# One two-layer transformer block on eight cores: the same operations in another order on four engines

## The chip, the cores and the metric

The kernel runs on 8 cores of one Trainium2 chip, each with its own share of the tokens and no exchange between them. The metric is the device time in microseconds (us) of the slowest core. A profile is one execution, recorded on its slowest core.

## The reference

Tokens have 128 features. The first layer is attention without biases (16 heads of 8 features, keys and values from a context of the same length) and a gated feed-forward step that also sees the token before; the second is attention with biases and an output projection, and a mixture of eight experts with the top two weighed. In short:

```python
x = x + attention(layernorm(x), ctx, Wq, Wk, Wv)              # 64 sequences of 64 tokens
xr, xk = mu * x + (1 - mu) * x_prev                           # one mu for r, one for k; x is layernorm(x)
x = x + sigmoid(xr @ W_r) * (relu(xk @ W_k) ** 2 @ W_v)
x = x + attention(layernorm(x), ctx, Wq, bq, Wk, bk, Wv, bv) @ Wo + bo
gu = layernorm(x) @ gate_up[e] + bias                         # eight experts e
act = (clip(up, -7, 7) + 1) * min(gate, 7) * sigmoid(1.702 * gate)
x = x + sum_e w[e] * (act @ down[e] + down_bias[e])           # w: softmax of the router, top 2 kept
```

## The kernel before

Each core has 512 tokens in 4 tiles of 128 (two sequences of 64 each). Attention is cut into 8 runs: runs 0 to 3 are the tiles of the first layer, 4 to 7 those of the second. The experts work on two halves of 256 tokens, so there are 16 units (unit u is expert u % 8 of half u // 8).

Every step is a small function that waits on its semaphores and issues a few instructions on one engine. At the end (from line 930) stand four hand-written lists of calls, one for each compute engine, and an engine runs its list strictly in order. The lists alone set the order of the work; the semaphores keep each step behind what it needs. Data comes by DMAs on SyncE's queue, in a fixed order (lines 909 to 927).

The steps of an attention run i, with engine: `scores` (TensorE, L501), `find_max` (VectorE, L509), in the first layer `scale_max` (VectorE, L516: the maximum times the norm's factor), `shift` (VectorE, L526 or L530), `turn_shifted` (TensorE, L535: transpositions back into the score bank), `exponentiate` (ScalarE, L543), `mix_values` (TensorE, L561), `normalise` (VectorE, L569 and L571). The second argument of several is the half (0 or 1) of the heads. Runs use two pairs of score banks in turn, so `scores(i)` waits for the exponentials of run i-2, and all runs share one bank for the mixed values.

Layer norms run as `measure_*` (VectorE, L192 and L194), `*_factor` and `*_offset` (GpSimd, L198 to L204) and `apply_*` (ScalarE, L208). `project_keys` makes six pieces: 0 and 1 for tiles 0 and 1, 2 for tiles 2 and 3, 3 to 5 for the second layer. VectorE builds the keys of tiles 0 and 1, GpSimd those of tiles 2 and 3 (`build_keys`, L364, from ScalarE's `copy_keys`), ScalarE the second layer's (`build_second_keys`, L375). `hold_clock` (L482) is a product of zeros whose result nobody reads.

The feed-forward step of tile t is `apply_mix`, `turn_mix`, `copy_mix`, `project_mix`, `activate_mix`, `square_mix`, `mix_kv` (L659), `finish_mix`. The second layer's queries are `apply_second`, `turn_tokens`, `copy_tokens`, `project_queries`, `copy_queries` (L472); its output is `turn_attention`, `copy_attention`, `project_out`, `add_projected`.

The expert weights are split into a high part (ScalarE, `split_hi`) and a low part (GpSimd, `split_lo`, L314) in eight pieces. A unit is `gate_up_unit` (TensorE, L837 to L839, six products into one of two banks; from unit 2 it waits until the unit two before has been read), its reading by ScalarE (`drain_unit` for units 0 to 3, with the gates done in pairs by `activate_gates`; `activate_unit` for the others), `clip_unit` (GpSimd, L871), `weigh_unit` and `act_unit` (VectorE, L878 and L888) and `down_unit` (TensorE, L898). `load_silu` (L306) loads ScalarE's table for the gates ahead of the first drain. The router is `route`, `rank_logits`, `rank_experts`, `weigh_experts`, `turn_weights`, `copy_weights`, `spread_weights`.

## Time and profile before

| | before |
|---|---|
| time, median of 3 runs | 78.34 us (78.33 to 78.69) |
| the profiled execution | 78.79 us |
| its span on the slowest core | 76.9 us (cores: 76.2 to 76.9) |
| granted TensorE clock, all cores | 1.00 |
| TensorE busy | 68.3 us, 89% |
| VectorE busy | 59.8 us, 78% |
| ScalarE busy | 52.0 us, 68% |
| GpSimd busy | 43.2 us, 56% |
| DMA engines, mean | 48 GB/s, 3.67 MB |

The span runs from the first to the last instruction on the core; the rest of the execution's time lies around it. Engines are PE (TensorE), PEld (its weight loads, which overlap its products), DVE (VectorE), ACT (ScalarE), POOL (GpSimd) and SP (SyncE). A row of the timeline gives start, duration, engine, line, operation, output and inputs, sizes and how many instructions it merges; a bracket at its end is the idle time before it and what ended that.

### The profile page before, as it was taken

Reading aid. Unit: us, or ns where it says so; the run is one execution under the profiler, and the core shown is the slowest. Engines: PE = TensorE matmul, PEld = TensorE weight load, DVE = VectorE, ACT = ScalarE, POOL = GpSimd, SP = SyncE. Lnnn points to the kernel's source line nnn. Section 1 sums busy time; section 2 is a strip of 40 time slices with the busy share of each in tenths; the row PEclk is TensorE's granted clock in tenths of the full one; section 3 lists DMA queues with packets and bytes.
Section 4 is the critical chain, followed back from the end, with each engine's and each line's share of the span. In section 5 each row is a group of like instructions: output and inputs, shape, how many; then the busy total and the mean of one; then the engine's idle time right before and its main releaser. Section 6 shows DMA issues by size and latency. Waiting matters only on the chain.

```text
span 76.9 us, 2554 instructions; the slowest of 8 cores (76.2 to 76.9 us)
## 1 busy us (share of the span) xinstructions
PE 68.3 (89%) x964; PEld 55.3 (72%) x964; DVE 59.8 (78%) x191; ACT 52.0 (68%) x138; POOL 43.2 (56%) x96
## 2 busy tenths in 40 slices
PE   3999999998978798979899776998999999999960
PEld 3779594737556694546794426888999999999950
DVE  3809699999999758799978899886394596698940
ACT  3311138899999998685868647899979568748200
POOL 7500304997984187895718979105674798434300
PEclk9999999999999999999999999999999999999999
DMA  1858619500000000160000000000000000000011
GB/s 7 233 179 227 184 49 334 191 18 0 9 4 0 0 13 0 32 243 2 13 0 0 9 0 0 0 9 0 0 0 4 9 0 0 0 0 0 9 68 68
DMA packets 2204, 3.67 MB, mean 48 GB/s; under 512 B 512, under 2 KB 1680, under 8 KB 2064
## 3 DMA queue, kind: packets, MB, share of 16 engines
q1 hardware_dynamic: 2048, 3.31, 14.0%
q10 hardware_dynamic: 144, 0.20, 0.7%
q8 instruction: 8, 0.13, 0.6%
q14 instruction: 4, 0.03, 0.1%
HBM read 3.25 MB, written 0.26 MB: 46 GB/s over the span
## 4 chain that ended last, share of the span: by engine, by line
PE 54%; DVE 17%; ACT 16%; issue 5%; POOL 5%; ACTq 0%; POOLq 0%
PE score_bank L478 5%; PE o_bank L898 5%; PE d_bank L898 5%; DVE neg_max L509 4%; PE score_bank L501 4%; PE score_bank L535 4%; DVE shifted L526 3%; ACT probs_t L543 3%; PE score_bank L801 2%; ACT k_second L375 2%; PE score_bank L837 2%; PE score_bank L839 2%; PE c_bank L837 2%; PE score_bank L838 2%; PE c_bank L839 2%
## 5 line engine op out<-in xcount | busy, mean ns | idle before, releaser
L871 POOL TENSOR_SCALAR up_one<-up_one 128x256 f32<-128x256 f32 x16 | 6.6, 415 | 9.0 <-ACT up_one L859 4.5
L509 DVE TENSOR_REDUCE neg_max<-score_bank 128x8 f32<-128x512 f32 x16 | 10.3, 681 | 0.5 <-PE score_bank L501 0.5
L535 PE MATMUL score_bank<-near_sb,shifted 128*128 128x128 f32 x64 | 9.3, 276 | 0.4 <-DVE shifted L526 0.4
L543 ACT ACTIVATE probs_t<-score_bank 128x512 f32<-128x512 f32 x16 | 9.0, 600 | 0.9 <-PE score_bank L535 0.8
L535 PEld LDWEIGHTS score_bank<-near_sb,shifted 128*128 128x128 f32 x64 | 7.2, 141 | 3.1 <-DVE shifted L526 3.1
L878 DVE SCALAR_TENSOR_TENSOR silu<-silu,score_bank 128x256 f32<-128x256 f32 x16 | 6.0, 414 | 0.9 <-PE score_bank L801 0.9
L561 PEld LDWEIGHTS o_bank<-v_bd,probs_t 128*32 128x32 f32 x512 | 5.1, 110 | 2.1 <-ACT probs_t L543 1.4
L888 DVE TENSOR_TENSOR act_e<-silu,up_one 128x256 f32<-128x256 f32 x16 | 6.5, 445 | 0.0
L375 ACT ACTIVATE k_second<-d_bank,masked_bk,keys_sb 128x512 f32<-128x512 f32 x8 | 5.9, 782 | 0.1
L561 PE MATMUL o_bank<-v_bd,probs_t 128*32 128x18 f32 x512 | 5.9, 187 | 0.0
L314 POOL TENSOR_TENSOR gu_lo<-w_gate_up,gu_hi 128x256 fp32r<-128x256 f32 x8 | 5.7, 727 | 0.0
L526 DVE SCALAR_TENSOR_TENSOR shifted<-score_bank,first_rstd,neg_scaled 128x512 f32<-128x512 f32 x8 | 5.6, 733 | 0.0
L198 POOL TENSOR_TENSOR first_var_eps<-first_moments,eps 128x1 f32<-128x1 f32 x4 | 0.8, 189 | 8.0 <-DVE first_moments L194 8.0
L530 DVE TENSOR_TENSOR shifted<-score_bank,neg_max 128x512 f32<-128x512 f32 x8 | 5.2, 680 | 0.0
L837 PE MATMUL c_bank<-xm_hi,gu_hi 128*128 128x256 f32 x16 | 4.9, 307 | 0.0
L837 PE MATMUL score_bank<-xm_hi,gu_hi 128*128 128x256 f32 x16 | 4.9, 306 | 0.0
L478 PE MATMUL score_bank<-zeros 128*128 128x256 f32 x8 | 3.8, 654 | 1.2 <-DVE zeros L235 1.2
L850 ACT ACTIVATE silu<-score_bank,gate_bias 128x256 f32<-128x256 f32 x6 | 2.9, 475 | 2.9 <-PE score_bank L839 2.9
L898 PE MATMUL o_bank<-w_down,act_e 128*128 128x128 f32 x32 | 4.6, 276 | 0.0
L839 PE MATMUL score_bank<-xm_hi,gu_lo 128*128 128x256 f32 x16 | 4.5, 283 | 0.0
L838 PE MATMUL score_bank<-xm_lo,gu_hi 128*128 128x256 f32 x16 | 4.5, 282 | 0.0
L839 PE MATMUL c_bank<-xm_hi,gu_lo 128*128 128x256 f32 x16 | 4.5, 282 | 0.0
(217 smaller groups left out, 210.7 us busy)
## 6 DMA issues: line engine op xcount, KB each, us to landing
w_gate_up<-in_gate_up SPq DMA_DIRECT2D x1, 1024.0 KB, 11.8
w_down<-in_down SPq DMA_DIRECT2D x1, 512.0 KB, 4.4
w_sq<-in_squares SPq DMA_DIRECT2D x1, 448.0 KB, 7.1
far_sb<-in_far SPq DMA_DIRECT2D x1, 256.0 KB, 6.4
out<-x_sb SPq DMA_DIRECT2D x2, 128.0 KB, 1.7
early_sb<-in_early ACTq DMA_DIRECT2D x1, 192.0 KB, 3.5
near_sb<-in_near SPq DMA_DIRECT2D x1, 192.0 KB, 3.4
x_sb<-in_x_in SPq DMA_DIRECT2D x1, 192.0 KB, 6.2
```

What stands on the lines that cost most here:

```text
L375: act.activation(k_second[:, :, :, h, :], d_bank[:].rearrange("p (t b k) -> p t b k", b=2, k=SEQ), ACT.Identity, bias=masked_bk[:, h:h + 1 ...
L478: pe.matmul(score_banks[1][1][:, 0:2 * P], zeros[:, 0:P], zeros[:], start=True, stop=True)
L509: dve.tensor_reduce(neg_max[:, i, s * HALF:(s + 1) * HALF], by_score(score_banks[i % 2][s][:]), AX.X, ALU.max, negate=True).then_inc(max_d ...
L526: dve.scalar_tensor_tensor(out, scored, first_rstd[:, t:t + 1], neg_scaled[:, t, s * HALF:(s + 1) * HALF].unsqueeze(2).to_broadcast([P, HA ...
L535: mm = pe.transpose(score_banks[i % 2][s][:, n * P:(n + 1) * P], shifted[i % 2][:, s, n * P:(n + 1) * P], ident[:])
L543: act.activation(probs_t[i % 2][:, s * PAIRS:(s + 1) * PAIRS, :], score_banks[i % 2][s][:].rearrange("p (n t) -> p n t", t=P), ACT.Exp, sc ...
L561: mm = pe.matmul(o_bank[tokens, 2 * VW * n:2 * VW * (n + 1)], probs_t[i % 2][:, n, tokens], v_bd[l][:, t, tokens.start // SEQ, n, 0:2 * VW ...
L837: pe.matmul(to, gu_hi[:, w_cols], xm_hi[:, tokens], start=True, stop=False)
L839: mm = pe.matmul(to, gu_lo[:, w_cols], xm_hi[:, tokens], start=False, stop=True)
L871: pool.tensor_scalar(up_one[k][:], up_one[k][:], LIMIT + 1.0, 1.0 - LIMIT, ALU.min, ALU.max).then_inc(clipped, 1)
L888: dve.tensor_tensor(act_e[k][:], silu[:, k], up_one[k][:], ALU.mult).then_inc(act_ready, 1)
L898: mm = pe.matmul(SUM_BANKS[g][:, tokens], act_e[k][:, tokens], w_down[:, e, :], start=False, stop=last and j == HALF_TILES - 1)
```

## The change

The four lists are permuted. The set of calls on each engine is the same, no function is changed, and the DMA list is the same. Moves are mostly by one to five places; `set_more_constants`, `build_second_keys`, `mix_values(2)`, `zero_rows` and `set_down_bias` go further. The diff, indentation taken off, without its last hunk (one exchange of `weigh_unit(12)` and `act_unit(10)`):

```diff
@@ -930,25 +930,25 @@
 @block.tensor
 def _(pe):
 warm_up(pe, 4)
+project_keys(pe, 0)
 centre_queries(pe)
-project_keys(pe, 0)
+hold_clock(pe, 1)
+hold_clock(pe, 1)
 project_first_queries(pe, 0)
+hold_clock(pe, 1)
+project_keys(pe, 1)
+scores(pe, 0)
 hold_clock(pe, 1)
 hold_clock(pe, 1)
 hold_clock(pe, 1)
-hold_clock(pe, 1)
-hold_clock(pe, 1)
+project_keys(pe, 2)
 project_first_queries(pe, 1)
-project_keys(pe, 1)
-scores(pe, 0)
+project_values(pe, 0)
 project_first_queries(pe, 2)
-project_values(pe, 0)
-project_keys(pe, 2)
-hold_clock(pe, 1)
 scores(pe, 1)
 turn_shifted(pe, 0, 0)
+turn_shifted(pe, 0, 1)
 project_keys(pe, 3)
-turn_shifted(pe, 0, 1)
 project_keys(pe, 4)
 project_keys(pe, 5)
 mix_values(pe, 0)
@@ -958,15 +958,15 @@
 project_values(pe, 1)
 mix_values(pe, 1)
 scores(pe, 3)
+turn_mix(pe, 0)
 turn_shifted(pe, 2, 0)
-turn_mix(pe, 0)
 turn_shifted(pe, 2, 1)
 project_mix(pe, 0)
-mix_values(pe, 2)
 mix_kv(pe, 0)
-turn_mix(pe, 1)
 turn_shifted(pe, 3, 0)
 turn_shifted(pe, 3, 1)
+turn_mix(pe, 1)
+mix_values(pe, 2)
 project_mix(pe, 1)
 mix_values(pe, 3)
 turn_tokens(pe, 0)
@@ -978,77 +978,77 @@
 turn_tokens(pe, 1)
 project_queries(pe, 1)
 mix_kv(pe, 2)
+turn_shifted(pe, 4, 0)
+turn_shifted(pe, 4, 1)
 scores(pe, 5)
 turn_mix(pe, 3)
-turn_shifted(pe, 4, 0)
-turn_shifted(pe, 4, 1)
+mix_values(pe, 4)
 project_mix(pe, 3)
-mix_values(pe, 4)
+turn_tokens(pe, 2)
+turn_attention(pe, 0)
+turn_shifted(pe, 5, 0)
 mix_kv(pe, 3)
-turn_tokens(pe, 2)
-turn_shifted(pe, 5, 0)
-turn_attention(pe, 0)
+turn_shifted(pe, 5, 1)
 project_queries(pe, 2)
-turn_shifted(pe, 5, 1)
 project_out(pe, 0)
+mix_values(pe, 5)
 scores(pe, 6)
-mix_values(pe, 5)
 turn_tokens(pe, 3)
 turn_attention(pe, 1)
 project_queries(pe, 3)
 project_out(pe, 1)
 scores(pe, 7)
+turn_shifted(pe, 6, 0)
+turn_shifted(pe, 6, 1)
 turn_moe(pe, 0)
-turn_shifted(pe, 6, 0)
+mix_values(pe, 6)
 turn_moe(pe, 1)
-turn_shifted(pe, 6, 1)
 turn_shifted(pe, 7, 0)
+turn_shifted(pe, 7, 1)
 route(pe, 0)
-turn_shifted(pe, 7, 1)
-mix_values(pe, 6)
+turn_attention(pe, 2)
 gate_up_unit(pe, 0)
 gate_up_unit(pe, 1)
-turn_attention(pe, 2)
+project_out(pe, 2)
 mix_values(pe, 7)
-project_out(pe, 2)
 turn_weights(pe, 0)
 gate_up_unit(pe, 2)
 turn_attention(pe, 3)
 gate_up_unit(pe, 3)
+project_out(pe, 3)
 start_sums(pe, 0)
-project_out(pe, 3)
 spread_weights(pe, 0)
 spread_weights(pe, 1)
 gate_up_unit(pe, 4)
+turn_moe(pe, 2)
 gate_up_unit(pe, 5)
-turn_moe(pe, 2)
+down_unit(pe, 0)
 spread_weights(pe, 2)
-down_unit(pe, 0)
-gate_up_unit(pe, 6)
 spread_weights(pe, 3)
 turn_moe(pe, 3)
 down_unit(pe, 1)
+gate_up_unit(pe, 6)
+route(pe, 1)
 down_unit(pe, 2)
-route(pe, 1)
 gate_up_unit(pe, 7)
 gate_up_unit(pe, 8)
 down_unit(pe, 3)
+gate_up_unit(pe, 9)
 down_unit(pe, 4)
-gate_up_unit(pe, 9)
-down_unit(pe, 5)
 gate_up_unit(pe, 10)
 gate_up_unit(pe, 11)
-down_unit(pe, 6)
+down_unit(pe, 5)
+gate_up_unit(pe, 12)
 turn_weights(pe, 1)
-gate_up_unit(pe, 12)
+gate_up_unit(pe, 13)
 spread_weights(pe, 4)
 spread_weights(pe, 5)
+down_unit(pe, 6)
+down_unit(pe, 7)
 start_sums(pe, 1)
-down_unit(pe, 7)
-gate_up_unit(pe, 13)
-gate_up_unit(pe, 14)
 spread_weights(pe, 6)
 spread_weights(pe, 7)
+gate_up_unit(pe, 14)
 gate_up_unit(pe, 15)
 down_unit(pe, 8)
 down_unit(pe, 9)
@@ -1066,9 +1066,9 @@
 copy_centred(act)
 copy_first_queries(act, 0)
 copy_first_queries(act, 1)
+copy_keys(act)
 copy_first_queries(act, 2)
 place_values(act, 0)
-copy_keys(act)
 exponentiate(act, 0, 0)
 exponentiate(act, 0, 1)
 build_second_keys(act, 0)
@@ -1082,84 +1082,84 @@
 apply_mix(act, 0)
 build_second_keys(act, 5)
 copy_mix(act, 0)
-exponentiate(act, 2, 0)
-exponentiate(act, 2, 1)
 build_second_keys(act, 6)
+build_second_keys(act, 7)
 activate_mix(act, 0)
 square_mix(act, 0)
-build_second_keys(act, 7)
+exponentiate(act, 2, 0)
 apply_mix(act, 1)
+exponentiate(act, 2, 1)
 split_hi(act, 0)
-split_hi(act, 1)
 copy_mix(act, 1)
 exponentiate(act, 3, 0)
 exponentiate(act, 3, 1)
 apply_second(act, 0)
 activate_mix(act, 1)
 square_mix(act, 1)
-split_hi(act, 2)
 copy_tokens(act, 0)
 apply_mix(act, 2)
 copy_queries(act, 0)
+copy_mix(act, 2)
+split_hi(act, 1)
+split_hi(act, 2)
 split_hi(act, 3)
+apply_second(act, 1)
 split_hi(act, 4)
-copy_mix(act, 2)
-apply_second(act, 1)
 copy_tokens(act, 1)
 activate_mix(act, 2)
 square_mix(act, 2)
 copy_queries(act, 1)
+split_hi(act, 5)
 apply_mix(act, 3)
-split_hi(act, 5)
-copy_mix(act, 3)
 exponentiate(act, 4, 0)
 exponentiate(act, 4, 1)
+copy_mix(act, 3)
 apply_second(act, 2)
 activate_mix(act, 3)
 square_mix(act, 3)
+copy_attention(act, 0)
 copy_tokens(act, 2)
-copy_attention(act, 0)
-copy_queries(act, 2)
 exponentiate(act, 5, 0)
 exponentiate(act, 5, 1)
-split_hi(act, 6)
-split_hi(act, 7)
+copy_queries(act, 2)
 apply_second(act, 3)
 copy_tokens(act, 3)
 copy_attention(act, 1)
 copy_queries(act, 3)
+split_hi(act, 6)
+split_hi(act, 7)
 apply_moe(act, 0)
+exponentiate(act, 6, 0)
+exponentiate(act, 6, 1)
 copy_moe(act, 0)
-exponentiate(act, 6, 0)
 apply_moe(act, 1)
 copy_moe(act, 1)
-exponentiate(act, 6, 1)
 exponentiate(act, 7, 0)
 exponentiate(act, 7, 1)
+copy_attention(act, 2)
 raise_first(act)
 load_silu(act)
 drain_unit(act, 0)
-copy_attention(act, 2)
 drain_unit(act, 1)
 activate_gates(act, 0)
+copy_attention(act, 3)
 copy_weights(act, 0)
-copy_attention(act, 3)
 drain_unit(act, 2)
+apply_moe(act, 2)
 drain_unit(act, 3)
 activate_gates(act, 1)
-apply_moe(act, 2)
+copy_moe(act, 2)
+apply_moe(act, 3)
 activate_unit(act, 4)
-apply_moe(act, 3)
-copy_moe(act, 2)
+copy_moe(act, 3)
 activate_unit(act, 5)
-copy_moe(act, 3)
 activate_unit(act, 6)
 activate_unit(act, 7)
 activate_unit(act, 8)
 activate_unit(act, 9)
 activate_unit(act, 10)
+activate_unit(act, 11)
 copy_weights(act, 1)
-activate_unit(act, 11)
 activate_unit(act, 12)
 activate_unit(act, 13)
 activate_unit(act, 14)
@@ -1169,59 +1169,59 @@
 def _(pool):
 zero_values(pool)
 first_factor(pool, 0)
-first_factor(pool, 1)
 build_keys(pool, 2, 0)
 build_keys(pool, 2, 1)
+first_factor(pool, 1)
+first_factor(pool, 2)
 build_keys(pool, 3, 0)
 build_keys(pool, 3, 1)
-first_factor(pool, 2)
+first_factor(pool, 3)
 mix_factor(pool, 0)
 mix_offset(pool, 0)
 scale_mix_weights(pool)
-first_factor(pool, 3)
 mix_factor(pool, 1)
 mix_offset(pool, 1)
 attend_factor(pool, 0)
 attend_offset(pool, 0)
-split_lo(pool, 0)
 mix_factor(pool, 2)
 mix_offset(pool, 2)
-zero_rows(pool)
+add_bias(pool, 0)
 attend_factor(pool, 1)
 attend_offset(pool, 1)
-split_lo(pool, 1)
+zero_rows(pool)
 mix_factor(pool, 3)
 mix_offset(pool, 3)
+split_lo(pool, 0)
+split_lo(pool, 1)
 split_lo(pool, 2)
 split_lo(pool, 3)
 attend_factor(pool, 2)
+add_bias(pool, 1)
 attend_offset(pool, 2)
-add_bias(pool, 0)
-add_bias(pool, 1)
 attend_factor(pool, 3)
 attend_offset(pool, 3)
 moe_factor(pool, 0)
 split_lo(pool, 4)
+moe_offset(pool, 0)
 split_lo(pool, 5)
-moe_offset(pool, 0)
-add_bias(pool, 2)
-add_bias(pool, 3)
+split_lo(pool, 6)
+split_lo(pool, 7)
 moe_factor(pool, 1)
 moe_offset(pool, 1)
-split_lo(pool, 6)
-split_lo(pool, 7)
 moe_rest(pool, 0)
 moe_rest(pool, 1)
+add_bias(pool, 2)
 clip_unit(pool, 0)
-clip_unit(pool, 1)
+add_bias(pool, 3)
 moe_factor(pool, 2)
 moe_offset(pool, 2)
+moe_factor(pool, 3)
+moe_offset(pool, 3)
+clip_unit(pool, 1)
 clip_unit(pool, 2)
 clip_unit(pool, 3)
-moe_factor(pool, 3)
-moe_offset(pool, 3)
+clip_unit(pool, 4)
 moe_rest(pool, 2)
-clip_unit(pool, 4)
 moe_rest(pool, 3)
 clip_unit(pool, 5)
 clip_unit(pool, 6)
@@ -1240,43 +1240,44 @@
 def _(dve):
 set_constants(dve)
 zero_second_values(dve)
+measure_first(dve, 0)
 build_first_keys(dve)
-measure_first(dve, 0)
-set_more_constants(dve)
+build_more_keys(dve)
 mask_key_bias(dve)
-build_more_keys(dve)
 find_max(dve, 0, 0)
 find_max(dve, 0, 1)
 scale_max(dve, 0)
-measure_first(dve, 1)
 shift(dve, 0, 0)
 shift(dve, 0, 1)
+measure_first(dve, 1)
+measure_first(dve, 2)
 find_max(dve, 1, 0)
 find_max(dve, 1, 1)
+measure_first(dve, 3)
 scale_max(dve, 1)
-measure_first(dve, 2)
 shift(dve, 1, 0)
 normalise(dve, 0)
 shift(dve, 1, 1)
 add_attention(dve, 0)
+set_more_constants(dve)
 measure_mix(dve, 0)
 find_max(dve, 2, 0)
 find_max(dve, 2, 1)
 scale_max(dve, 2)
-measure_first(dve, 3)
 shift(dve, 2, 0)
+normalise(dve, 1)
 shift(dve, 2, 1)
-normalise(dve, 1)
+add_attention(dve, 1)
 find_max(dve, 3, 0)
 find_max(dve, 3, 1)
-add_attention(dve, 1)
+measure_mix(dve, 1)
 scale_max(dve, 3)
-measure_mix(dve, 1)
 shift(dve, 3, 0)
 shift(dve, 3, 1)
 finish_mix(dve, 0)
 measure_second(dve, 0)
 normalise(dve, 2)
+set_select(dve)
 add_attention(dve, 2)
 measure_mix(dve, 2)
 normalise(dve, 3)
@@ -1290,56 +1291,55 @@
 shift(dve, 4, 1)
 finish_mix(dve, 2)
 measure_second(dve, 2)
-set_biases(dve)
 find_max(dve, 5, 0)
 find_max(dve, 5, 1)
+normalise(dve, 4)
 shift(dve, 5, 0)
 shift(dve, 5, 1)
-normalise(dve, 4)
 finish_mix(dve, 3)
-set_select(dve)
 measure_second(dve, 3)
 add_projected(dve, 0)
 measure_moe(dve, 0)
+normalise(dve, 5)
+set_biases(dve)
 find_max(dve, 6, 0)
-normalise(dve, 5)
 find_max(dve, 6, 1)
+add_projected(dve, 1)
 shift(dve, 6, 0)
-add_projected(dve, 1)
+shift(dve, 6, 1)
 measure_moe(dve, 1)
-shift(dve, 6, 1)
 find_max(dve, 7, 0)
 find_max(dve, 7, 1)
 shift(dve, 7, 0)
 shift(dve, 7, 1)
-set_down_bias(dve)
+normalise(dve, 6)
 rank_logits(dve, 0)
-normalise(dve, 6)
 rank_experts(dve, 0)
 weigh_experts(dve, 0)
 normalise(dve, 7)
 add_projected(dve, 2)
 measure_moe(dve, 2)
+set_down_bias(dve)
 add_projected(dve, 3)
+measure_moe(dve, 3)
 weigh_unit(dve, 0)
-measure_moe(dve, 3)
+act_unit(dve, 0)
 weigh_unit(dve, 1)
-act_unit(dve, 0)
-act_unit(dve, 1)
 weigh_unit(dve, 2)
 weigh_unit(dve, 3)
+act_unit(dve, 1)
+act_unit(dve, 2)
+act_unit(dve, 3)
 weigh_unit(dve, 4)
-act_unit(dve, 2)
 rank_logits(dve, 1)
-act_unit(dve, 3)
+rank_experts(dve, 1)
 act_unit(dve, 4)
 weigh_unit(dve, 5)
 weigh_unit(dve, 6)
+weigh_unit(dve, 7)
 act_unit(dve, 5)
 act_unit(dve, 6)
-rank_experts(dve, 1)
 weigh_experts(dve, 1)
-weigh_unit(dve, 7)
 act_unit(dve, 7)
 weigh_unit(dve, 8)
 weigh_unit(dve, 9)
```

## Rows read from the trace of the kernel before

**Rows 1.** The page, part 1: busy us (share of the span) and instructions of each engine.

```profile
PE 68.3 (89%) x964; PEld 55.3 (72%) x964; DVE 59.8 (78%) x191; ACT 52.0 (68%) x138; POOL 43.2 (56%) x96
```

**Rows 2.** Busy us in stretches: PE, PEld, DVE, ACT, POOL, granted clock, DMA share, GB/s.

```profile
20.00:30.00 10.00, 8.57 (x177) 6.13 (x169) 8.39 (x26) 9.50 (x28) 6.71 (x18) 1.00 0.02 5
...
40.00:50.00 10.00, 8.34 (x180) 5.55 (x179) 8.68 (x24) 7.47 (x21) 7.43 (x17) 1.00 0.01 2
...
60.00:70.00 10.00, 10.00 (x87) 9.98 (x87) 7.95 (x32) 6.60 (x18) 6.62 (x11) 1.00 0.00 0
```

**Rows 3.** Timeline, 0 to 12 us: start, us, engine, line, operation, tiles, count, idle.

```profile
5.17 0.63 PE L337 MATMUL o_bank<-keys_sb 128*128 128x128 f32 x2
...
6.32 1.79 PE L482 MATMUL score_bank<-zeros 128*128 128x128 f32 x10
...
8.17 0.39 PE L337 MATMUL o_bank<-near_sb,keys_sb 128*128 128x128 f32 x2
...
9.80 1.28 DVE L509 TENSOR_REDUCE neg_max<-score_bank 128x8 f32<-128x512 f32 x2
...
11.12 0.23 DVE L516 SCALAR_TENSOR_TENSOR neg_scaled<-neg_max,first_rstd,zeros 128x16 f32<-128x16 f32 x1
...
11.27 0.29 DVE L192 BATCH_NORM_STATS2 first_stats<-x_sb 128x6 f32<-128x128 f32 x1
...
11.69 0.72 DVE L526 SCALAR_TENSOR_TENSOR shifted<-score_bank,first_rstd,neg_scaled 128x512 f32<-128x512 f32 x1
```

**Rows 4.** Timeline, 12 to 20 us: GpSimd, VectorE and ScalarE around the second maximum.

```profile
13.29 4.04 POOL L364 TENSOR_TENSOR k_first<-keys,keys_sb 128x512 f32<-128x512 f32 x4 [0.61 <-ACT keys L358]
...
14.30 1.06 DVE L516 SCALAR_TENSOR_TENSOR neg_scaled<-neg_max,first_rstd,zeros 128x16 f32<-128x16 f32 x1
...
14.88 2.79 ACT L375 ACTIVATE k_second<-d_bank,masked_bk,keys_sb 128x512 f32<-128x512 f32 x4
...
15.70 0.72 DVE L526 SCALAR_TENSOR_TENSOR shifted<-score_bank,first_rstd,neg_scaled 128x512 f32<-128x512 f32 x1
...
18.31 0.60 ACT L543 ACTIVATE probs_t<-score_bank 128x512 f32<-128x512 f32 x1 [0.16 <-PE score_bank L535]
```

**Rows 5.** Line 516 of the kernel: duration in ns, least, median and greatest.

```profile
L516 DVE SCALAR_TENSOR_TENSOR neg_scaled<-neg_max,first_rstd,zeros x4: 228/234/1065, 11.1 to 23.3; 128x16 f32<-128x16 f32 x4
```

**Rows 6.** Timeline, 30 to 40 us.

```profile
30.58 1.09 PE L501 MATMUL score_bank<-k_second,q_second 64*64 64x512 f32 x8
...
34.21 1.09 PE L501 MATMUL score_bank<-k_second,q_second 64*64 64x512 f32 x8
...
36.03 1.09 ACT L543 ACTIVATE probs_t<-score_bank 128x512 f32<-128x512 f32 x2
...
37.16 0.49 ACT L208 ACTIVATE xn<-x_sb,attend_shift_by,attend_rstd 128x128 f32<-128x128 f32 x1
...
39.72 0.37 ACT L472 ACTIVATE q_second<-c_bank,keys_sb 128x128 f32<-128x128 f32 x1
```

**Rows 7.** Timeline, 40 to 50 us.

```profile
40.27 1.09 PE L501 MATMUL score_bank<-k_second,q_second 64*64 64x512 f32 x8
...
41.29 0.74 PE L561 MATMUL o_bank<-v_bd,probs_t 128*32 128x18 f32 x64
...
43.92 1.09 PE L501 MATMUL score_bank<-k_second,q_second 64*64 64x512 f32 x8
...
44.36 0.29 DVE L192 BATCH_NORM_STATS2 moe_stats<-x_sb 128x6 f32<-128x128 f32 x1
...
49.62 1.28 ACT L306 ACT_TABLE_LOAD   x1
```

**Rows 8.** Timeline, 50 to 62 us: the first drained unit and gate/up unit 2.

```profile
51.02 0.46 ACT L858 ACTIVATE silu<-c_bank,gate_bias 128x256 f32<-128x256 f32 x1
...
52.61 0.36 PE L837 MATMUL c_bank<-xm_hi,gu_hi 128*128 128x256 f32 x1
```

**Rows 9.** Timeline, 62 to 77 us: the last eight down units.

```profile
70.51 3.73 PE L898 MATMUL d_bank<-w_down,act_e 128*128 128x128 f32 x32
```

2 lines of the change are left out of this document (1 added, 1 removed).

## The prediction

> **What bounds the kernel now.** I read the busy shares first, then the busy time in stretches of ten microseconds, then the timeline stretch by stretch beside the chain that ended last. TensorE is busy for 89% of the span and no other engine above 78% [rows 1]. The stretches say more than that mean. From 20 to 30 us ScalarE is busy 9.50 of 10 us while TensorE is at 8.57; from 40 to 50 us nobody is above 8.7, so that stretch is bound by chains of short steps between engines; from 60 to 70 us TensorE is busy for all 10.00 [rows 2]. So there are four stages: a head (to 12 us) bound by VectorE's first keys and maxima, a stretch (12 to 30) bound by ScalarE's queue, a middle (30 to 51) bound by hand-overs, and an end in which TensorE is the bound. An order can save only where a wait stands ahead of the step that is late; where an engine is full, an order moves nothing.
>
> **How I cost it.** No instruction is added or removed. I walked the new lists by hand: each step starts when its engine's previous step has let go and its semaphores have come, with durations from the rows. What counts at each stage is how many microseconds the late step comes earlier (minus) or later (plus) than its row of before. Times marked "new" are such sums, estimates from rows.
>
> **Head: VectorE gains about 0.8 us.** Keys piece 0 now goes ahead of the centring product, which takes 0.42 us less of waiting [rows 3], and the first statistics move into the time in which VectorE waits for it. Before, the first maximum starts at 9.80, behind the second key build. In the new order three clock-holding calls instead of five stand ahead of the second key product, so that it ends near 7.9 (it starts at 8.17 before, and ends 0.39 later), the build ends at 9.2, the tiny key-bias step follows, and the maximum starts at new 9.30. Two maxima (1.28) and the scaling (0.23) give 10.85. The statistics that stood ahead of the first shift (11.27 to 11.69, 0.42) have moved behind it: the shift starts at new 10.92 instead of 11.69, that is -0.77 [rows 3]. The cost of fewer holding products is bounded by the same rows: they are the only work between the queries and the second keys, the granted clock is 1.00 in every stretch [rows 2], and there are still six such calls; I take zero.
>
> **What is left of it at ScalarE.** Values and the third query piece now come behind three more holding calls and the far keys: the second scores end at new 12.5, and VectorE has two statistics (0.84) to do before the second maximum, new 13.05. ScalarE copies keys and queries earlier but the values (four copies, to new 13.5) still stand ahead of the first exponentials. Its long run of four second-layer key builds starts at new 14.61 instead of 14.88, -0.27 [rows 4]. Then comes the exponential of run 1, second half: it needs both shifts of run 1, and these need the scaling of the second maximum.
>
> **One step decides the head.** Here the trace shows something that a count of durations hides. The scaling (128x16) takes 228 to 234 ns except once: 1065 ns [rows 5]. That one starts at 14.30, and GpSimd is then in its four key builds, 1.01 us each from 13.29, so that the second begins at 14.30 and the scaling ends as that build does [rows 4]. In the new order the far keys reach GpSimd at 10.94; it makes two builds (to 12.96), two norm factors (0.85 each) and starts the third build at new 14.70. VectorE comes to its scaling at new 14.67: 13.05 + two maxima + one more statistics. That is a tie. If VectorE is first, shift 1 starts at 14.98 (15.70 before) and the late exponential at 17.85 instead of 18.31, -0.46. If GpSimd is first, the scaling ends at 15.76 and the exponential starts at 18.44, +0.13 [rows 4]. The rows can't separate the two, so the sum takes the middle, -0.16, and keeps both ends.
>
> The Trainium skill ("SBUF — State Buffer", section "SBUF: two separate sides") has the rule that fits: a VectorE operation with two SBUF inputs and a GpSimd operation share a port pair, whoever starts first holds it for its whole instruction, and the other blocks fully. By that rule, the trace agrees: 1065 against 230 ns, and the end falls on the end of the build. A count without the rule would give -0.46 for the head and nothing else.
>
> **12 to 30 us: carried on unchanged.** ScalarE is full, so moving key builds 6 and 7 and the exponentials of run 2 against each other changes who waits, not when the queue ends. My walk brings the scores of run 4 (second layer's first) at new 30.11 from 30.58 [rows 6] in the unblocked case, the -0.46 carried on; it has the same offset in the feed-forward steps. The constants that move on VectorE (about 0.1 us a piece) lie in waits. GpSimd's zeroing of rows now stands behind the second attention norm: the down-bias and down-weight DMAs on SyncE's queue, which wait for it, leave near 31.6 instead of 29.9, and their first readers are beyond 50 us: nothing.
>
> **Middle: it gives back 0.45 us.** Three placements are late ones. (a) Both transpositions of run 4 now stand ahead of the scores of run 5. They wait for shifts that end at new 33.8, so these scores start at 34.56 instead of 34.21 [rows 6]: +0.35 although all before it was 0.46 early. In return the exponentials of run 4 start at 34.5 instead of 36.03, 1.5 early [rows 6], but nobody late waits for them. (b) GpSimd's four low-part splits now stand together ahead of the third attention norm, which is applied at new 37.8 instead of 37.16, +0.64 [rows 6]. (c) ScalarE copies the queries of tile 2 behind both exponentials of run 5: new 40.5 instead of 39.72, +0.78; the scores of run 6 therefore start at 41.26 instead of 40.27, +1.0 [rows 6, 7]. Half of it comes back: the values of run 5 are mixed ahead of these scores (new 40.6 against 41.29), so attention 1 and its projection are ready in time, the splits of parts 6 and 7 no longer stand ahead of the fourth norm, and the scores of run 7 start at new 43.9, against 43.92 before [rows 7]. Net at this point: zero where the head had -0.46, so the middle costs +0.45 (bounds: 0, if the early exponentials and mixes bring as much as (a) to (c) cost; +0.8, the largest single lateness, if nothing comes back).
>
> **Entry into the experts: +0.13 us.** Behind the scores of run 7 VectorE now makes both shifts of run 6 before the statistics of the second expert norm, new 45.45 instead of 44.36 [rows 7], and ScalarE splits parts 6 and 7 ahead of the first norm. Routing ends 0.75 late, and the table load for the gates (1.28 us) starts at 50.35 instead of 49.62, the first drain at 51.75 instead of 51.02, +0.73 [rows 7, 8]. What covers most of it: before, TensorE got to gate/up unit 2 only at 52.61, behind a projection and the turned weights, when drain 0 had long ended [rows 8]. In the new order unit 2 waits for drain 0, near 52.65. The second drains are late as well (fifth unit +0.2), and by unit 7 my walk has TensorE 0.13 behind. Bounds: 0.06 and the whole 0.73.
>
> **End: zero.** The same set of products is left for TensorE and it is full [rows 2]; the eight last down units run back to back (3.73 us) [rows 9], and VectorE's last product is ready 0.4 us ahead of its unit in my walk. If that cover went, VectorE's queue of eight weighings and products would show, at 0.4 us each.
>
> **Sum.** -0.16 + 0.45 + 0.13 = +0.42 us. The profiled execution took 78.79 us (76.9 of span and 1.9 around it), so its counterpart would take 79.2; it lay 0.45 above the median of 78.34, so the median goes to 78.8.
>
> **Rivals.**
> - *The middle doesn't pay (faster).* VectorE wins the tie, and (a) to (c) only delay steps that have slack, because the exponentials of runs 4 and 5 are early. Then -0.46 stays and the entry gives +0.06: 77.9. For it: the middle has idle time on every engine [rows 2]. Against it: (c) lies straight on the scores, and these were in the chain that ended last.
> - *The late drains decide (slower).* The entry costs its full 0.73 because TensorE's units 4 to 6 each wait for a drain: -0.16 + 0.45 + 0.73 = +1.0: 79.4. It decides from the point at which the gates' drain comes more than about 0.7 us behind its row of before; with GpSimd first at the tie it is 79.7.
> - *The order does nothing.* The head's -0.46 and the middle's +0.45 cancel and the entry is absorbed: 78.3 to 78.5.
>
> **How the numbers follow.** Forecast (both outcomes of the tie, 78.5 to 79.1): 0.42. Faster rival: 0.20. Late drains: 0.20. Nothing: 0.18. A measurement of this kernel tells about 0.5% (0.39 us) from no change. Faster than 77.95: 0.21. Within: the third rival and the lower part of the forecast, 0.33. Slower than 78.73: 0.46. The range takes the forecast and most of both sides: 77.8 to 79.6.
>
> **What the new profile would show.** Right: first maximum near 9.3; a scaling of either 0.23 or about 1 us near 14.7; scores of run 4 near 30.1 or 30.7, of run 5 near 34.6 to 35.2; queries of tile 2 copied behind the exponentials of run 5; scores of run 7 near 43.9 to 44.5; table load near 50.4 to 51; TensorE without a gap beyond 60. Wrong: scores of run 7 well before 43.5 (then the middle paid nothing), or TensorE waiting for drained units beyond 58 (then the entry is dearer than I have it).

## The result and the profile after

Over 20 runs of each the changed kernel takes 78.38 us against 78.64 us (medians); the ratio is 0.9969, with a 95% interval of 0.9958 to 0.9979, so it is 0.24 us faster (0.0031 of 78.64). The forecast was 0.42 us slower, with a range of 77.8 to 79.6. The time lies in the range, the sign is wrong. The profiled execution took 78.33 us, with a span of 76.5 (78.79 and 76.9 before). What failed is worked out in the part on why the prediction was wrong: the sum averaged the two outcomes of a tie in the head, and it charged the entry into the experts with a delay that did not come.

The page of the changed kernel, part 1, and its busy time in the stretches of [rows 2]:

```profile
PE 67.7 (89%) x964; PEld 55.0 (72%) x964; DVE 60.2 (79%) x191; ACT 51.6 (67%) x138; POOL 43.5 (57%) x96
```

```profile
20.00:30.00 10.00, 7.87 (x174) 6.49 (x178) 8.45 (x27) 9.03 (x27) 4.53 (x12) 1.00 0.02 5
...
40.00:50.00 10.00, 8.75 (x184) 6.22 (x185) 8.35 (x29) 6.74 (x20) 7.08 (x16) 1.00 0.01 2
...
60.00:70.00 10.00, 10.00 (x87) 9.93 (x86) 7.48 (x30) 6.26 (x17) 6.08 (x9) 1.00 0.00 0
```

TensorE's share is the same 89% as in [rows 1]. ScalarE has lost some of its load from 20 to 30 us (9.03 against 9.50), the middle still has no full engine, and the end is as full as before.

The head, to set beside [rows 3, 4] (timeline of the changed kernel):

```profile
7.18 0.39 PE L337 MATMUL o_bank<-near_sb,keys_sb 128*128 128x128 f32 x2
...
8.95 1.28 DVE L509 TENSOR_REDUCE neg_max<-score_bank 128x8 f32<-128x512 f32 x2
...
10.27 0.24 DVE L516 SCALAR_TENSOR_TENSOR neg_scaled<-neg_max,first_rstd,zeros 128x16 f32<-128x16 f32 x1
...
10.54 1.41 DVE L526 SCALAR_TENSOR_TENSOR shifted<-score_bank,first_rstd,neg_scaled 128x512 f32<-128x512 f32 x2
```

```profile
14.27 0.21 DVE L516 SCALAR_TENSOR_TENSOR neg_scaled<-neg_max,first_rstd,zeros 128x16 f32<-128x16 f32 x1
14.40 2.04 POOL L364 TENSOR_TENSOR k_first<-keys,keys_sb 128x512 f32<-128x512 f32 x2
...
14.52 0.75 DVE L526 SCALAR_TENSOR_TENSOR shifted<-score_bank,first_rstd,neg_scaled 128x512 f32<-128x512 f32 x1
...
17.07 1.09 ACT L543 ACTIVATE probs_t<-score_bank 128x512 f32<-128x512 f32 x2
```

The second key product starts at 7.18 (8.17 before), the first maximum at 8.95 (9.80), the first shift at 10.54 (11.69). Then the tie: VectorE is at its scaling at 14.27 and GpSimd starts its third build at 14.40. VectorE won by 0.13 us, the scaling took 0.21 instead of 1.06 us, and the exponentials of run 1 run as one piece from 17.07 to 18.16; before, the second half started at 18.31 and ended at 18.91. All eight cores agree on the tie: before, that scaling takes 1.06 or 1.07 us on every core, after 0.21 or 0.22 on every core.

The middle and the entry, beside [rows 6 to 9]:

```profile
29.67 1.09 PE L501 MATMUL score_bank<-k_second,q_second 64*64 64x512 f32 x8
```

```profile
34.30 1.09 PE L501 MATMUL score_bank<-k_second,q_second 64*64 64x512 f32 x8
...
37.25 0.49 ACT L208 ACTIVATE xn<-x_sb,attend_shift_by,attend_rstd 128x128 f32<-128x128 f32 x1 [1.13 <-POOL attend_shift_by L204]
...
39.86 0.36 ACT L472 ACTIVATE q_second<-c_bank,keys_sb 128x128 f32<-128x128 f32 x1
...
40.68 1.09 PE L501 MATMUL score_bank<-k_second,q_second 64*64 64x512 f32 x8
```

```profile
43.57 1.09 PE L501 MATMUL score_bank<-k_second,q_second 64*64 64x512 f32 x8 [0.19 <-ACT q_second L472]
...
44.82 0.28 DVE L192 BATCH_NORM_STATS2 moe_stats<-x_sb 128x6 f32<-128x128 f32 x1
...
49.71 1.28 ACT L306 ACT_TABLE_LOAD   x1
...
51.99 0.38 PE L837 MATMUL c_bank<-xm_hi,gu_hi 128*128 128x256 f32 x1 [0.30 <-ACT up_one L859]
```

```profile
70.06 3.73 PE L898 MATMUL d_bank<-w_down,act_e 128*128 128x128 f32 x32
```

| step (start, us) | before | after | after minus before | my walk, tie won | after minus before, from the first maximum | my walk, from the first maximum |
|---|---|---|---|---|---|---|
| scores of run 4 | 30.58 | 29.67 | -0.91 | -0.47 | -0.06 | +0.03 |
| scores of run 5 | 34.21 | 34.30 | +0.09 | +0.35 | +0.94 | +0.85 |
| third attention norm applied | 37.16 | 37.25 | +0.09 | +0.64 | +0.94 | +1.14 |
| queries of tile 2 copied | 39.72 | 39.86 | +0.14 | +0.78 | +0.99 | +1.28 |
| scores of run 6 | 40.27 | 40.68 | +0.41 | +0.99 | +1.26 | +1.49 |
| scores of run 7 | 43.92 | 43.57 | -0.35 | -0.02 | +0.50 | +0.48 |
| statistics of the second expert norm | 44.36 | 44.82 | +0.46 | +1.09 | +1.31 | +1.59 |
| table load for the gates | 49.62 | 49.71 | +0.09 | +0.73 | +0.94 | +1.23 |
| gate/up unit 2 | 52.61 | 51.99 | -0.62 | +0.04 | +0.23 | +0.54 |
| last eight down units | 70.51 | 70.06 | -0.45 | +0.12 | +0.40 | +0.62 |

The last two columns subtract on each page the start of its own first maximum (9.80 before, 8.95 after, 9.30 in my walk). My walk gives no start for the last row; +0.12 is its sum with the tie won.

The pattern is the one forecast (a head that is early, a middle that gives much of it back, late scores of run 6), but the column of my walk lies 0.3 to 0.7 us too late all along. Counted from the first maximum, the walk meets the scores of run 7 within 0.02 us, has the steps of the middle ahead of them up to 0.3 too late, and is 0.3 too late again from the statistics of the second expert norm on. Unit 2 does wait for the first drain as forecast, 0.30 us, and it starts 2.28 us behind the table load, where I had 2.30.

Part of that offset is between cores, not between kernels. The first maximum on the earliest and the latest core of either execution (timelines of before on cores 7 and 1, then of after on cores 3 and 7):

```profile
9.13 1.28 DVE L509 TENSOR_REDUCE neg_max<-score_bank 128x8 f32<-128x512 f32 x2
```

```profile
9.80 1.28 DVE L509 TENSOR_REDUCE neg_max<-score_bank 128x8 f32<-128x512 f32 x2
```

```profile
8.36 1.28 DVE L509 TENSOR_REDUCE neg_max<-score_bank 128x8 f32<-128x512 f32 x2
```

```profile
9.03 1.28 DVE L509 TENSOR_REDUCE neg_max<-score_bank 128x8 f32<-128x512 f32 x2
```

One list of instructions starts its first maximum up to 0.67 us apart on different cores. The row that I started from, 9.80, is the latest core of its execution; the median of its eight cores is 9.48, and of the changed kernel 8.94. So the gain at the first maximum is 0.53 by medians, 0.77 from latest core to latest core (9.80 against 9.03) and 0.85 by the two pages, and the page of before overstates by some 0.3 us how early everything behind it comes.

Behind the first maximum the cores hardly differ. From its start to the end of the core's span it is 67.0 to 67.1 us on all eight cores before, and 67.4 to 67.5 on all eight after (span of each core less the start of its first maximum; spans are known to 0.1). So in these two executions the change made the first maximum earlier and everything behind it 0.4 us longer. This stretch serves below as a second measure beside the time. It leaves out the start, which differs from core to core and from one execution to the next, and of each kernel it is the median of the eight cores of one execution.

### The profile page after: what moved, and what is told of

It reads as the page before. It is cut to its first block, busy times and chain, and to the rows that moved or that the text cites. A ratio compares the mean times of both kernels' runs of the same rounds, so it can differ in the third digit from the quotient of the medians.

```text
span 76.5 us, 2554 instructions; the slowest of 8 cores (75.8 to 76.5 us)
## 1 busy us (share of the span) xinstructions
PE 67.7 (89%) x964; PEld 55.0 (72%) x964; DVE 60.2 (79%) x191; ACT 51.6 (67%) x138; POOL 43.5 (57%) x96
## 4 chain that ended last, share of the span: by engine, by line
PE 56%; ACT 19%; POOL 10%; issue 6%; DVE 5%; ACTq 0%
ACT k_second L375 6%; PE score_bank L478 5%; PE o_bank L898 5%; PE d_bank L898 5%; PE score_bank L535 4%; POOL gu_lo L314 4%; ACT v_bd L399 4%; ACT probs_t L543 3%; PE score_bank L501 3%; PE score_bank L801 3%; PE o_bank L561 3%; PE score_bank L482 3%; PE c_bank L837 3%; PE score_bank L837 3%; POOL attend_rstd L200 2%
## 5 line engine op out<-in xcount | busy, mean ns | idle before, releaser
L535 PE MATMUL score_bank<-near_sb,shifted 128*128 128x128 f32 x64 | 8.7, 276 | 0.0
L888 DVE TENSOR_TENSOR act_e<-silu,up_one 128x256 f32<-128x256 f32 x16 | 7.0, 475 | 0.0
L364 POOL TENSOR_TENSOR k_first<-keys,keys_sb 128x512 f32<-128x512 f32 x4 | 4.1, 1042 | 4.9 <-ACT keys L358 4.9
L501 PE MATMUL score_bank<-k_second,q_second 64*64 64x512 f32 x32 | 4.4, 615 | 0.2 <-ACT q_second L472 0.2
L838 PE MATMUL c_bank<-xm_lo,gu_hi 128*128 128x256 f32 x16 | 4.5, 282 | 0.0
```

Of the source, the lines that this page charges most:

```text
L535: mm = pe.transpose(score_banks[i % 2][s][:, n * P:(n + 1) * P], shifted[i % 2][:, s, n * P:(n + 1) * P], ident[:])
L838: pe.matmul(to, gu_hi[:, w_cols], xm_lo[:, tokens], start=False, stop=False)
L888: dve.tensor_tensor(act_e[k][:], silu[:, k], up_one[k][:], ALU.mult).then_inc(act_ready, 1)
```

## The experiments

All ratios are to the kernel before; 0.001 is 0.08 us. "The stretch" is that from the first maximum to the end of the span: 67.1 us before, 67.5 in the changed kernel. For the first four runs I cut the lists of all engines in three, at points where both kernels have made the same calls: the head, the middle, and the experts' part. The later runs move or drop a few calls each.

**1. Changed head, all else as before.** The four lists are those of the change up to here, and those of before behind it:

```diff
 project_keys(pe, 5)        # TensorE: changed list to here
 copy_mix(act, 0)           # ScalarE
 mix_offset(pool, 1)        # GpSimd
 shift(dve, 2, 0)           # VectorE
```

> The four lists are the changed ones up to the sixth key product on TensorE, the first feed-forward copy on ScalarE, the second feed-forward offset on GpSimd and the first shift of run 2 on VectorE; behind that they are those of before. Theory (the head is 0.77 us early at the last exponential of run 1 and all later work hangs on it): this alone takes 0.6 to 0.8 us off the kernel before, ratio 0.990 to 0.992, and the scores of run 7 start near 43.2 against 43.92. Rival (the head's gain is swallowed by the middle's own chains, and what is gained in all comes from the later lists): within 0.2 us of before, ratio 0.998 to 1.001.

Measured: 0.9937, 0.9915 to 0.9959, that is -0.50 us.

```profile
43.19 1.09 PE L501 MATMUL score_bank<-k_second,q_second 64*64 64x512 f32 x8
...
48.88 1.28 ACT L306 ACT_TABLE_LOAD   x1
```

Both rows are 0.73 to 0.74 us ahead of [rows 7], and the exponentials of run 1 end 0.71 earlier: nothing behind the head eats its gain. The time moved by 0.50, less than the page says and 0.1 less than the theory's least, for the offset between cores just shown; the profiled execution of before was also 0.15 us above its median. The stretch is 67.1 us, as before. So all that the head gains, it gains by its first maximum; the won tie, worth 0.45 us of the stretch in run 6, makes good what else comes later in the new head. The rival falls.

**2. Head of before, the changed middle and experts.**

```diff
 project_keys(pe, 5)        # the same cuts; before up to here, the change behind
```

> The head of before with the changed lists behind it. Theory (middle +0.42, entry and end -0.10): 0.3 us slower than before, ratio 1.004; the scores of run 7 near 44.3. Rival (the gain comes from the later lists): 0.2 us or more faster than before, ratio 0.997 or less.

Measured: 1.0057, 1.0035 to 1.0080: +0.45 us. With the first run this adds up: -0.50 + 0.45 = -0.05 against -0.24 measured, within the intervals. The stretch says the same: 67.5 us, 0.4 longer than before. All of the gain is in the head.

**3. The changed kernel with the middle of before.**

```diff
 scores(pe, 7)              # TensorE: the old list from the head's cut to here
 split_hi(act, 7)           # ScalarE (with the queries of tile 3)
 split_lo(pool, 5)          # GpSimd
 measure_moe(dve, 1)        # VectorE (with the last shift of run 6)
```

> The changed kernel with the middle of before (from the head's cut to the scores of run 7 on TensorE, the last splits on ScalarE, the splits 4 and 5 on GpSimd, the last shift of run 6 and the second expert statistics on VectorE). Theory (the middle costs 0.42): 0.4 us faster than the changed kernel, 0.65 faster than before, ratio 0.991 to 0.993. Rival (the new middle fits the new head, and the losses I saw in it are made up elsewhere): the same as the changed kernel or slower, ratio 0.997 or more.

Measured: 0.9932, 0.9911 to 0.9953: the new middle costs 0.29 us (0.9969 against 0.9932). Expected was 0.42, and the stretch gives 0.4 (67.1 against 67.5), within the uncertainty of the time (about 0.2 either way). Since this version differs from run 1 only in the experts' part, that part gains 0.04 us behind the old middle, which is nothing; the stretches too differ by no more than 0.1.

**4. The changed kernel with the experts' part of before.**

```diff
 scores(pe, 7)              # the old list behind the cuts of run 3
-turn_shifted(pe, 6, 0)
-turn_shifted(pe, 6, 1)
 turn_moe(pe, 0)
-mix_values(pe, 6)
+turn_shifted(pe, 6, 0)
 turn_moe(pe, 1)
+turn_shifted(pe, 6, 1)
 ...
```

> The changed head and middle with the experts' part of before. Theory (entry and end are worth -0.10 together): 0.1 us slower than the changed kernel, ratio to before 0.998. Rival as forecast (the entry costs 0.13 or more): 0.1 to 0.3 us faster than the changed kernel, ratio 0.993 to 0.996.

Measured: 1.023, 1.0199 to 1.0260: 1.8 us slower than before, far from both. The windows of its slowest core show what happened (columns as in [rows 2]), and the list of cores how wide it was:

```profile
44.00:47.00 3.00, 1.19 (x14) 0.56 (x6) 2.97 (x8) 1.84 (x5) 2.02 (x5) 1.00 0.00 0
47.00:49.00 2.00, 2.00 (x12) 2.00 (x13) 1.77 (x4) 1.28 (x4) 1.69 (x4) 0.62 0.00 0
49.00:50.00 1.00, 1.00 (x7) 0.97 (x6) 0.38 (x3) 0.35 (x1) 0.00 (x0) 0.50 0.00 0
50.00:51.00 1.00, 1.00 (x60) 0.70 (x61) 0.14 (x1) 0.59 (x2) 0.00 (x0) 0.55 0.00 0
51.00:52.00 1.00, 1.00 (x35) 0.96 (x24) 0.66 (x4) 0.98 (x3) 0.00 (x0) 1.00 0.00 0
```

```profile
core 1: 78.4 us, clock 0.977
core 2: 77.0 us, clock 1.000
```

The first two windows on core 2 of the same execution:

```profile
44.00:47.00 3.00, 1.19 (x14) 0.57 (x6) 2.96 (x8) 1.83 (x5) 2.01 (x5) 1.00 0.00 0
47.00:49.00 2.00, 2.00 (x21) 1.83 (x25) 1.90 (x6) 1.52 (x4) 1.68 (x4) 1.00 0.00 0
```

From 44 to 47 us TensorE is busy for 1.19 of 3 us: it stands at the second expert transposition, which waits 1.81 us for the norm whose statistics the changed middle has put behind both shifts. Right after that the granted clock is 0.62, then 0.50 and 0.55, the lower of its two levels (1.2 GHz) for most of 4 us, on four of the eight cores (0, 1 and 3 of one die, 6 of the other). The other four stay at 1.00, though core 2 has the same 1.19 of 3 us: the gap goes before the fall, but doesn't bring it every time. In the eight executions of this kernel it came on one to five cores, not always the same ones. The cores on which it came set the time: their stretch is 69.4 to 69.6 us, that of the others 68.2 to 68.3. In the changed kernel both transpositions and the mixed values of run 6 stand ahead of that expert transposition, TensorE is busy for 2.37 us from 44 to 47, and the clock stays at 1.00. So the experts' part has to be judged together with the middle: worth next to nothing behind the old one, needed behind the new one.

**5. The same with the gap filled** by eight products of zeros:

```diff
+fill(pe, 8)                # zeros into an unused quarter of c_bank
 turn_moe(pe, 1)
```

> The version with the changed head and middle and the experts' order of before (ratio 1.023), with eight products of zeros for TensorE in the gap ahead of the second expert transposition, into a part of a bank that nobody uses then. Theory (its loss is the granted clock that fell to 0.50 to 0.62 from 47 to 51 us behind a stretch of 3 us with TensorE busy for 1.19): all cores keep 1.00 and the time falls to 78.3 to 78.8, ratio 0.996 to 1.002. Rival (the order itself makes the wait): at most 0.3 us better, ratio above 1.018.

Measured: 1.0069, 1.0043 to 1.0095. All cores are at 1.00 again, and 1.27 us come back (1.0230 to 1.0069), so the clock was most of the loss. But it is not at the level of the changed kernel: 0.79 us (1.0069 against 0.9969) are left. They are the order itself: the stretch is 68.3 us, that of the four cores of run 4 that kept their clock, and 0.8 above the changed kernel's. Which wait inside the experts' part makes them up was not followed. My theory was right on the clock and too low by 0.4 us on the rest.

**6. The tie given to GpSimd.**

```diff
 build_keys(pool, 2, 0)
+first_factor(pool, 1)
 build_keys(pool, 2, 1)
-first_factor(pool, 1)
-first_factor(pool, 2)
 build_keys(pool, 3, 0)
+first_factor(pool, 2)
 build_keys(pool, 3, 1)
```

> The changed kernel with GpSimd's head reordered: the norm factor of tile 1 one place earlier and that of tile 2 one place later, so that GpSimd is inside its key builds without a pause when VectorE comes to the scaling of run 1. Theory (the share of the gain that I split in two hangs on who comes first): the scaling takes about 1 us instead of 0.21, shift 1 starts 0.8 to 1.0 later than 14.52, the last exponential of run 1 near 18.1 to 18.4, and the time is 0.3 to 0.7 us above the changed kernel, ratio to before 1.001 to 1.006. Rival (GpSimd's builds are not what held it): the scaling stays at 0.2 us and the ratio at 0.997.

Measured: 1.0034, 1.0008 to 1.0059. Nothing but GpSimd's order differs from the changed kernel.

```profile
13.09 2.04 POOL L364 TENSOR_TENSOR k_first<-keys,keys_sb 128x512 f32<-128x512 f32 x2
...
14.13 1.04 DVE L516 SCALAR_TENSOR_TENSOR neg_scaled<-neg_max,first_rstd,zeros 128x16 f32<-128x16 f32 x1
...
15.20 0.75 DVE L526 SCALAR_TENSOR_TENSOR shifted<-score_bank,first_rstd,neg_scaled 128x512 f32<-128x512 f32 x1
```

GpSimd runs two builds from 13.09 to 15.13, VectorE comes at 14.13, as the second begins, and gets its scaling done at 15.17, as it ends; shift 1 starts at 15.20 instead of 14.52, though this core's first maximum was 0.14 earlier (8.81). All eight cores show 1.04 or 1.05 us. This one step is worth 0.0065, or 0.51 us (0.45 by the stretch, 67.9), more than the whole gain of the change.

**7. Before, with statistics in the shadow of the held scaling.**

```diff
+measure_first(dve, 2)
 scale_max(dve, 1)
-measure_first(dve, 2)
```

> The kernel before with one step moved: the statistics of tile 2 stand ahead of the scaling of run 1 instead of behind it. In the kernel before the scaling is held until GpSimd's build ends, so the statistics (0.4 us) would run in its shadow. Theory: the scaling starts 0.4 later, ends at the same time, shift 1 starts 0.4 earlier, and since ScalarE's queue is the limit behind it only 0.1 to 0.3 us of it reach the end: ratio 0.996 to 0.999. Rival (the scaling would then miss a gap and wait for the next build): no gain or a loss, ratio 1.000 or more.

Measured: 0.9973, 0.9956 to 0.9989. One moved call brings 0.21 us (0.3 by the stretch, 66.8), about as much as the whole change with its 206 changed lines. The scaling arrives later, so it is held for less (771 ns) and the statistics are already made:

```profile
L516 DVE SCALAR_TENSOR_TENSOR neg_scaled<-neg_max,first_rstd,zeros x4: 231/240/771, 10.8 to 22.7; 128x16 f32<-128x16 f32 x4
```

**8. Without the three products of zeros ahead of the far keys** (changed head and experts, old middle).

```diff
 scores(pe, 0)
-hold_clock(pe, 1)
-hold_clock(pe, 1)
-hold_clock(pe, 1)
 project_keys(pe, 2)
```

> The changed head and experts with the middle of before, and without the three products of zeros between the scores of run 0 and the far keys. Theory (ScalarE's queue is what limits the head now, and it starts with the values): the far keys and values come 0.66 earlier, the first value copy starts near 11.1, the last exponential of run 1 0.2 to 0.4 earlier; ratio to before 0.988 to 0.990. Rival (these products buy clock, or the far data has not landed): a stretch with granted clock below 1.00, or the same time, ratio 0.993 or more.

Measured: 1.0055, 1.0034 to 1.0076, against 0.9932 with them: 0.97 us slower for 0.66 us of work taken away. The stretch says the same, 68.0 against 67.1.

```profile
10.09 2.04 POOL L364 TENSOR_TENSOR k_first<-keys,keys_sb 128x512 f32<-128x512 f32 x2 [4.77 <-ACT keys L358]
...
10.20 0.97 DVE L516 SCALAR_TENSOR_TENSOR neg_scaled<-neg_max,first_rstd,zeros 128x16 f32<-128x16 f32 x1
...
11.01 1.62 ACT L399 COPY v_bd<-e_bank 64x256 f32<-64x256 f32 x4
```

The same rows on core 1 of this execution:

```profile
9.82 0.23 DVE L516 SCALAR_TENSOR_TENSOR neg_scaled<-neg_max,first_rstd,zeros 128x16 f32<-128x16 f32 x1
...
10.01 2.04 POOL L364 TENSOR_TENSOR k_first<-keys,keys_sb 128x512 f32<-128x512 f32 x2 [4.16 <-ACT keys L358]
```

Counted from each core's first maximum the values start 0.66 earlier than in run 3 (11.01 less 8.88, against 11.77 less 8.98), as expected. But GpSimd's first build starts at 10.09, 0.11 us ahead of the scaling of run 0, and now both scalings are held (0.97 and 0.82 us). The granted clock is 1.00 throughout. Core 1 is the control inside the same execution: there VectorE came first, by 0.19 us, its first scaling took 0.23 (its second was held like the others', 0.84), and its stretch is 67.4 us against 68.0 to 68.1 on the seven cores that lost. So the products of zeros did not buy clock here; they kept GpSimd out of VectorE's way.

**9. The same, with the far keys copied one step later.**

```diff
-copy_keys(act)
 copy_first_queries(act, 2)
+copy_keys(act)
```

> The version without the three products of zeros (ratio 1.0055), with one more step moved: ScalarE copies the far keys behind the third piece of queries, so GpSimd's first build starts near 11.2, behind the first scaling (10.2), instead of at 10.09. Theory (the loss of the version without them was two scalings held by GpSimd's builds, 0.97 and 0.82 us; its values came earlier as expected): both scalings take 0.2 us again, the values still start 0.4 earlier than in the changed kernel (near 11.3), the last exponential of run 1 near 17.2, ratio to before 0.988 to 0.991. Rival (the products of zeros were needed for TensorE's rate, or the values' start doesn't matter): ratio 0.993 or more with both scalings short.

Measured: 0.9918, 0.9892 to 0.9945. 

```profile
10.41 0.23 DVE L516 SCALAR_TENSOR_TENSOR neg_scaled<-neg_max,first_rstd,zeros 128x16 f32<-128x16 f32 x1
...
11.48 1.62 ACT L399 COPY v_bd<-e_bank 64x256 f32<-64x256 f32 x4
11.74 2.05 POOL L364 TENSOR_TENSOR k_first<-keys,keys_sb 128x512 f32<-128x512 f32 x2 [5.64 <-ACT keys L358]
...
14.67 0.23 DVE L516 SCALAR_TENSOR_TENSOR neg_scaled<-neg_max,first_rstd,zeros 128x16 f32<-128x16 f32 x1 [0.18 <-POOL first_rstd L200]
```

Both scalings take 0.23 us, GpSimd starts at 11.74, and 1.1 us come back from one moved call. It is the fastest version measured, 0.65 us faster than before and a little short of the theory, though its interval overlaps those of runs 1 and 3. The same edits with the old experts' part, which I tried for the size of the entry, gave:

> The kernel before with the changed head, without the three products of zeros ahead of the far keys and with the far keys copied behind the third piece of queries. Expected as its sister with the changed experts' part (0.9918): 0.991 to 0.993. If the two expert parts differ by more than 0.3 us here, the entry has a size of its own after all.

Measured: 0.9958, 0.9925 to 0.9991, with single times from 77.89 to 80.62; the profiled one took 79.52 with a span of only 76.2, so its excess lies outside the span. By the times it doesn't tell the two experts' parts apart, nor whether taking the zeros away gains anything over run 1 (0.9937). The stretch bounds both: 67.1 here, 67.0 with the changed experts' part, 67.1 in runs 1 and 3. Neither is worth more than about 0.1 us of it.

**10. Statistics of tile 3 moved out of the way as well.**

```diff
-measure_first(dve, 3)
 scale_max(dve, 1)
 ...
 set_more_constants(dve)
+measure_first(dve, 3)
```

> As the previous one, and the statistics of tile 3 stand behind the constants instead of ahead of the scaling of run 1. Theory (VectorE's path to the shifts of run 1 is the other limit of the head): the scaling starts near 13.85 and finds GpSimd in short norm steps, so everything behind it comes up to 0.4 earlier: ratio 0.984 to 0.989. Rivals: it lands inside a build again and takes up to 1 us (then no gain or a loss, 0.990 to 0.995), or ScalarE is the limit by then (the same as the previous one within 0.1 us).

Measured: 0.9987, 0.9965 to 1.0008: worse than run 9 by 0.5 us, by 0.3 in the stretch (67.3). Neither the theory nor a rival.

```profile
12.15 2.04 POOL L364 TENSOR_TENSOR k_first<-keys,keys_sb 128x512 f32<-128x512 f32 x2 [5.88 <-ACT keys L358]
...
15.08 0.23 DVE L516 SCALAR_TENSOR_TENSOR neg_scaled<-neg_max,first_rstd,zeros 128x16 f32<-128x16 f32 x1 [0.59 <-POOL first_rstd L200]
...
18.54 0.19 POOL L198 TENSOR_TENSOR first_var_eps<-first_moments,eps 128x1 f32<-128x1 f32 x1 [0.77 <-DVE first_moments L194]
```

There was nothing to gain: the scaling waits 0.59 us for its norm factor, which GpSimd makes behind its two builds, and it starts 5.58 us behind the first maximum (15.08 less 9.50), to the hundredth where it was in run 9 (14.67 less 9.09). The statistics had stood in that wait and cost nothing. In their new place they stand ahead of the maxima of run 2, which come 0.38 later so counted (18.77 less 9.50, against 17.98 less 9.09), and GpSimd waits 0.77 us for them with all its later norm steps behind.

**11. The middle's placements (a) and (c), undone one at a time.** For (a):

```diff
-turn_shifted(pe, 4, 0)
-turn_shifted(pe, 4, 1)
 scores(pe, 5)
 turn_mix(pe, 3)
+turn_shifted(pe, 4, 0)
+turn_shifted(pe, 4, 1)
+project_mix(pe, 3)
 mix_values(pe, 4)
-project_mix(pe, 3)
 ...
+copy_mix(act, 3)
 exponentiate(act, 4, 0)
 exponentiate(act, 4, 1)
-copy_mix(act, 3)
 ...
-normalise(dve, 4)
 shift(dve, 5, 0)
 shift(dve, 5, 1)
+normalise(dve, 4)
```

> The changed kernel with placement (a) undone: scores of run 5 and the fourth mix transposition ahead of the transpositions of run 4, the products of mix 3 ahead of the mixed values of run 4, and their neighbours on ScalarE and VectorE as before. Theory (of the middle's cost of 0.29 us this placement, which delays the scores by 0.35 in my walk, is the largest part): 0.1 to 0.3 us faster than the changed kernel, ratio to before 0.993 to 0.996. Rival (the cost sits in the queries of tile 2 or in the splits): ratio 0.997.

Measured: 1.0008, 0.9989 to 1.0028. For (c):

```diff
+project_queries(pe, 2)
 turn_shifted(pe, 5, 1)
-project_queries(pe, 2)
 project_out(pe, 0)
+scores(pe, 6)
 mix_values(pe, 5)
-scores(pe, 6)
 ...
+copy_queries(act, 2)
 exponentiate(act, 5, 0)
 exponentiate(act, 5, 1)
-copy_queries(act, 2)
```

> The changed kernel with placement (c) undone: the queries of tile 2 are projected and copied ahead of the second half of run 5, and the scores of run 6 stand ahead of the mixed values of run 5. Theory as forecast (these scores come 0.4 late, but half or more comes back before the scores of run 7): scores of run 6 near 39.9, of run 7 unchanged or 0.1 earlier, ratio 0.996 to 0.998. Rival (this is where the middle's 0.29 sits): ratio 0.993 to 0.994.

Measured: 1.0087, 1.0066 to 1.0107. Undoing what I had called losses makes the kernel slower, by 0.3 and 0.9 us; both theories and both rivals miss. The stretch confirms only the second: 68.1 us with (c) undone, 0.6 more than the changed kernel, but 67.5 with (a) undone, the same. So that undoing (a) costs anything is not shown, only that it gains nothing. The second one shows why, first the changed kernel, then this run:

```profile
40.01 0.74 PE L561 MATMUL o_bank<-v_bd,probs_t 128*32 128x18 f32 x64 [0.24 <-ACT probs_t L543]
...
41.84 1.29 DVE L509 TENSOR_REDUCE neg_max<-score_bank 128x8 f32<-128x512 f32 x2 [0.30 <-PE score_bank L501]
```

```profile
40.55 1.09 PE L501 MATMUL score_bank<-k_second,q_second 64*64 64x512 f32 x8
...
41.56 0.74 PE L561 MATMUL o_bank<-v_bd,probs_t 128*32 128x18 f32 x64
...
43.47 1.28 DVE L509 TENSOR_REDUCE neg_max<-score_bank 128x8 f32<-128x512 f32 x2
```

The scores of run 6 do start earlier, at 40.55, though this core began its first maximum 0.6 us later than that of the changed kernel's page. But the mixed values of run 5 come at 41.56 instead of 40.01, and VectorE's list has their normalisation ahead of the maxima of run 6, so these start at 43.47 instead of 41.84, 1.0 us later when each is counted from its first maximum. TensorE's placement and VectorE's order belong together.

**12. The middle divided, and (b) alone.** First and second part of the old middle, cut at the scores of run 4:

```diff
 scores(pe, 4)              # TensorE
 apply_second(act, 1)       # ScalarE, and split 4
 attend_offset(pool, 2)     # GpSimd
 shift(dve, 4, 1)           # VectorE
```

> The changed kernel with the first part of the old middle: on TensorE to the scores of run 4, on ScalarE to split 4 and the second norm of tile 1, on GpSimd to the third attention offset (so placement (b), the splits ahead of that norm, is undone here), on VectorE to the last shift of run 4. Theory after the runs so far (undoing (a) or (c) alone made it slower, so the middle's cost of 0.29 us sits in what is left: the exponentials of run 2 held back behind two key builds, or the splits): ratio to before 0.993 to 0.995. Rival (the old middle is only good as a whole, its parts fit each other): 0.997 or more.

Measured: 0.9961, 0.9942 to 0.9980, a gain of 0.06 us over the changed kernel that the intervals don't separate (0.1 by the stretch, 67.3). It lies between theory and rival.

> The changed kernel with the second part of the old middle, from there to the scores of run 7 and their neighbours: (a) and (c) undone on all engines together. Theory (cost sits in the first part): 0.997 or more. Rival (it sits in (a) and (c) as I forecast, but only undone together): 0.993 to 0.995.

Measured: 1.0023, 1.0004 to 1.0042. With (a) and (c) undone together and on all engines it is still slower than the changed kernel, by 0.4 us (0.5 by the stretch, 67.9), as the theory had it. But the two halves don't add up: 0.06 gained and 0.42 lost, where both together gain 0.29. The old second part is only good behind the old first part, so the middle's cost can't be laid on single placements. Last, only GpSimd's list of the middle as before:

```diff
+split_lo(pool, 0)
 mix_factor(pool, 2)
 mix_offset(pool, 2)
-add_bias(pool, 0)
+zero_rows(pool)
 attend_factor(pool, 1)
 attend_offset(pool, 1)
-zero_rows(pool)
+split_lo(pool, 1)
 mix_factor(pool, 3)
 mix_offset(pool, 3)
-split_lo(pool, 0)
-split_lo(pool, 1)
 split_lo(pool, 2)
 split_lo(pool, 3)
 attend_factor(pool, 2)
-add_bias(pool, 1)
 attend_offset(pool, 2)
+add_bias(pool, 0)
+add_bias(pool, 1)
 ...
-moe_offset(pool, 0)
 split_lo(pool, 5)
+moe_offset(pool, 0)
```

> The changed kernel with only GpSimd's list of the middle as before: splits 1 to 3 spread among the norm steps (b), zeroing earlier. Theory (the third attention norm comes 0.09 late by the profile, although the head is 0.9 early at the scores of run 4, and everything up to the scores of run 6 hangs on it): 0.994 to 0.996. Rival (other waits stand behind it): 0.997.

Measured: 0.9945, 0.9922 to 0.9968.

```profile
36.15 0.49 ACT L208 ACTIVATE xn<-x_sb,attend_shift_by,attend_rstd 128x128 f32<-128x128 f32 x1 [0.19 <-POOL attend_shift_by L204]
```

```profile
43.27 1.09 PE L501 MATMUL score_bank<-k_second,q_second 64*64 64x512 f32 x8 [0.19 <-ACT q_second L472]
```

Its page is that of a core which starts like the changed kernel's (first maximum at 8.96 and 8.95), so the rows can be set side by side: the third attention norm is applied 1.10 us earlier (36.15 against 37.25) and the scores of run 7 start 0.30 earlier (43.27 against 43.57). The stretch is 67.1 us, 0.3 below the changed kernel's. The times agree in sign, with 0.0024 or 0.19 us, but the two intervals overlap. So GpSimd's order, with the splits of (b) and the biases and the zeroing beside them, carries most of the middle's cost behind the new lists of the other engines: 0.3 of 0.4 us by the stretch, 0.19 of 0.29 by the times. Together with the old first part of the other engines' lists, its first part brought only 0.1.

## Why the prediction was wrong

*Head, the term that failed first.* The mechanism was right and was named as the one step that decides the head: the scaling of run 1 is held while GpSimd builds. The price was right too: with the tie won -0.46 forecast, -0.50 measured for the head alone; GpSimd first against VectorE first 0.59 forecast, 0.51 measured. The step that failed is the choice to take the middle of the two, -0.16. A tie is either won or lost, and it was won on all eight cores. That is 0.34 us of the miss of 0.66 (-0.24 against +0.42). The margin was 0.13 us, with both engines 0.3 to 0.4 us ahead of my walk by the same cause, the earlier second keys. That VectorE stood first in my walk at all, at 14.67 against 14.70, was luck: 13.05 with two maxima (1.28) and one more statistics (0.42) is 14.75, which would have put VectorE second. These steps took 1.59 us (12.68 to 14.27), less than their sum.

*The tie alone doesn't explain the sign.* With it won, my sum would still have been +0.12, slower. By the times of runs 1 and 3 the rest of the miss is 0.16 in the middle and 0.17 in the entry. Those terms are differences of such runs, and each is uncertain by about 0.2.

*Start of the head.* I had the first maximum at 9.30; it came at 8.95. I worked from a row that belongs to the latest core of its execution, at 9.80. Forecast was a gain of 0.50 there; it was 0.53 by medians and 0.77 between the latest cores, and the latest core sets the time. So the gain by two pages (0.75 at the end of the exponentials of run 1, 0.73 all through run 1 of the experiments) is larger than what the times give (0.50), and how much of the remaining difference is the start, a single execution of each can't say.

*12 to 30 us.* "Carried on unchanged" held: in the run with the head alone the offset is nearly the same at the exponentials of run 1 (0.71) and at the table load (0.74).

*Middle.* Forecast +0.45, measured +0.29 by the times and +0.4 by the stretch; counted from the first maximum, the scores of run 7 came within 0.02 us of my walk. So the size was right as far as it can be measured, and the reasons were so only in part. (b) was right in kind and is most of it. (a) and (c) were charged as losses: undoing (a) gains nothing, and undoing (c) costs 0.6 to 0.9 us. The early mixed values of run 5, which I had counted only toward attention 1 and its projection, are what VectorE's order waits for. For the early exponentials of run 4, dismissed with "nobody late waits for them", no run shows a use.

*Entry, the second term that failed.* Forecast +0.13, measured -0.04 by the times and between 0 and -0.1 by the stretch, behind the old middle. The step that was too long is the one from the scores of run 7 to the statistics of the second expert norm: 1.55 us in my walk (43.9 to 45.45), 1.25 on the page (43.57 to 44.82). From there on the walk held: 4.90 us forecast and 4.89 measured to the table load, 2.30 and 2.28 from it to unit 2. The cover that I had counted on is there too, and covers all: behind the old middle the changed experts' part has the table load 0.45 us later from the first maximum on (49.33 less 8.98 in run 3, 48.88 less 8.98 in run 1), and at the end nothing of it is left. That the experts' part can't be priced apart from the middle is the larger lesson of run 4, where the old entry behind the new middle cost 2.05 us against the changed kernel.

*End.* Zero forecast; in the page unit 2 is 0.62 early and the last down units 0.45, so 0.17 is lost on the way, of a size that the times can't show.

*Chances.* The time, 0.24 us below before, lies between the first rival (0.44 below) and the third (0.04 below to 0.16 above). I gave faster by over 0.5% 0.21 and within 0.5% 0.33; the result lies within.

*The shared port.* The scaling takes 0.21 us where VectorE is 0.13 ahead of the build and 0.23 where it is 0.19 ahead; it takes 1.04 where it comes as a build begins and 0.97 where it comes 0.11 behind its start. By the rule of the Trainium skill ("SBUF — State Buffer", section "SBUF: two separate sides") whoever starts first holds the port pair for its whole instruction. The runs agree, in both directions.

## What to carry to other kernels

When two engines meet at a shared resource within a few tenths of a microsecond, price both outcomes, forecast one of them and not their mean, and look for the cheapest edit that settles the tie, because it can be worth more than the rest of a reordering: here two moved calls cost 0.51 us, another gained 0.21, and three idle products were worth 0.97. Before calling a step late, follow every engine's own list from it: an early result counts if another engine's order stands behind it. Lists of several engines have to be changed, tested and undone together, stage by stage, because the two halves of one stage can each look good or bad alone and not add up. And compare two kernels from the first step that they have in common, here the first maximum, on every core: it takes the uneven start out of the comparison.

## What the runs showed of the hardware

- A VectorE instruction with two SBUF inputs of 16 columns (0.23 us) takes 0.77 to 1.07 us when it meets GpSimd's 128x512 tensor operation of 1.04 us, and ends with it. The outcome was the same on all eight cores of every profiled execution but one: in run 8 one core of eight, on which VectorE was 0.19 us ahead, escaped.
- TensorE's granted clock fell to its lower level for about 4 us right after 3 us in which it was busy for 1.19; with products of zeros in the gap it stayed at 1.00 on all cores, and 1.27 us came back. It fell on four of eight cores, while another with the same 1.19 us kept 1.00, and on one to five cores in eight executions. In the changed kernel the transpositions and the mixed values of run 6 fill that place, and in its profiled execution no core lost clock (0.998 to 1.00).
- In the first 9 us the cores of one execution, with the same instructions, come up to 0.67 us apart before and after (first maximum 9.13 to 9.80, 8.36 to 9.03) and 1.02 in run 7 (8.51 to 9.53), with the granted clock given as 1.00. Before, the ten products of zeros ahead of the second keys take 1.79 us on the latest core (from 6.32) and 1.28 us on the earliest (from 6.16). From the first maximum to the end the same cores agree within 0.2 us. What sets the moment was not tried.
